# Reordering the squared sums, the query transposes and one key transpose in a fused two-layer attention and expert kernel

## Time and profile before

| | |
|---|---|
| time, median of 3 | 1135.2 us (1134.92 to 1140.46) |
| profiled execution | 1134.92 us, span 1133.2 us |
| PE busy | 1104.0 us, 97% |
| PE weight loads busy | 936.8 us, 83% |
| DVE busy | 938.3 us, 83% |
| ACT busy | 614.2 us, 54% |
| POOL busy | 552.4 us, 49% |
| granted TensorE clock | 0.9 or more in all 40 slices |
| attention stage, 120 to 700 us: DVE `k_junk<-q_rows` | x196, 102.8 us, mean 579 ns (277 min, 288 median, 1384 max) |

### The profile page before, as it was taken

How to read it: one execution, slowest core, us unless ns; L and a number is a source line. 1 busy time by engine, 2 the same in 40 slices (tenths; PEclk the granted TensorE clock), 3 DMA queues, 4 the chain that set the end, 5 groups by cost and what they waited for, 6 DMA issues and landing times.

```text
span 1133.2 us, 19582 instructions
## 1 busy us (share of the span) xinstructions
PE 1104.0 (97%) x6275; PEld 936.8 (83%) x6275; DVE 938.3 (83%) x2282; ACT 614.2 (54%) x1472; POOL 552.4 (49%) x473
## 2 busy tenths in 40 slices
PE   8899999999999999999999999989999999999998
PEld 8788888898888888889888888877888878687786
DVE  6879889989988998998998899899787768784355
ACT  5655566465566556656556645664544445434432
POOL 4435556566447555555654755543343203235542
PEclk9999999999999999999999999999999999999999
DMA  7034454454455446445445544450222212863316
GB/s 278 2 103 148 142 189 145 152 187 147 158 171 183 138 142 198 137 151 184 159 149 168 179 138 158 150 169 10 73 73 84 79 54 85 294 256 110 89 43 261
DMA packets 161643, 162.53 MB, mean 143 GB/s; under 512 B 12274, under 2 KB 118770, under 8 KB 161286
## 3 DMA queue, kind: packets, MB, share of 16 engines
q1 hardware_dynamic: 156054, 148.95, 40.1%
q0 software_dynamic: 3760, 8.40, 2.4%
q10 hardware_dynamic: 1728, 3.93, 0.9%
HBM read 106.71 MB, written 58.46 MB: 146 GB/s over the span
## 4 chain that ended last, share of the span: by engine, by line
PE 49%; DVE 30%; issue 10%; ACT 6%; POOL 4%; DMA 0%; DVEq 0%; ACTq 0%
PE bank L428 11%; PE bank L430 11%; PE bank L429 11%; DVE k_junk L1443 8%; PE bank L2563 5%; ACT probs L1058 4%; PE bank L2412 3%; DVE probs L1509 3%; DVE p_blocks L1495 3%; DVE row_max L1472 3%; PE bank L2575 2%; POOL k_rstd L761 2%; DVE k_junk L1415 2%; DVE q_blocks L1466 2%; POOL pt_lo L798 2%
## 5 line engine op out<-in xcount | busy, mean ns | idle before, releaser
L798 POOL TENSOR_TENSOR pt_lo<-p_back,pt_hi 128x512 fp32r<-128x512 f32 x118 | 156.1, 1333 | 239.5 <-ACT pt_hi L1047 239.4
L1058 ACT ACTIVATE probs<-bank,exp_bias,q_rstd 128x256 f32<-128x256 f32 x256 | 140.4, 558 | 60.4 <-DVE exp_bias L1480 60.0
L428 PE MATMUL bank<-wkv_hi,kv_src_lo 128*128 128x256 f32 x512 | 145.8, 285 | 0.2
L429 PE MATMUL bank<-wkv_lo,kv_src_hi 128*128 128x256 f32 x512 | 145.0, 283 | 0.0
L430 PE MATMUL bank<-wkv_hi,kv_src_hi 128*128 128x256 f32 x512 | 144.9, 283 | 0.0
L1495 DVE STREAM_TRANSPOSE p_blocks<-probs 128x512 f32<-128x512 f32 x118 | 124.2, 1091 | 2.0
L1443 DVE CUSTOM_DVE_ANT_0 k_junk<-q_rows 128x128 f32<-128x128 f32 x256 | 125.5, 545 | 0.1
L428 PE MATMUL bank<-wo_hi,o_lo 128*128 128x512 f32 x256 | 105.8, 413 | 9.4 <-DVE x_sb L1514 8.2
L1051 ACT ACTIVATE o_hi<-bank 128x512 fp32r<-128x512 f32 x64 | 38.1, 596 | 137.9 <-PE bank L430 137.9
L1472 DVE TENSOR_REDUCE row_max<-bank 128x2 f32<-128x512 f32 x128 | 84.6, 686 | 24.7 <-PE bank L430 22.5
L430 PE MATMUL bank<-wo_hi,o_hi 128*128 128x512 f32 x256 | 101.8, 398 | 0.0
(11 more groups left out here) (307 smaller groups left out, 3059.0 us busy)
## 6 DMA issues: line engine op xcount, KB each, us to landing
p_dram<-p_blocks SPq DMA_DIRECT2D x118, 256.0 KB, 2.0
p_back<-p_dram SPq DMA_DIRECT2D x118, 256.0 KB, 3.0
q_dram<-q_blocks SPq DMA_DIRECT2D x58, 256.0 KB, 3.8
q_back<-q_dram SPq DMA_DIRECT2D x58, 256.0 KB, 2.9
weights<-r_w SPq DMA_DIRECT2D x16, 768.0 KB, 9.5
wq_raw<-wq SPq DMA_DIRECT2D x28, 256.0 KB, 4.1
wo_raw<-wo SPq DMA_DIRECT2D x28, 256.0 KB, 3.8
wkv_raw<-wkv SPq DMA_DIRECT2D x14, 256.0 KB, 3.8
```

The costliest lines, as they stand in the source:

```text
L428: eng.matmul(out_ap, a_lo, b_hi, start=start, stop=False)
L429: eng.matmul(out_ap, a_hi, b_lo, start=False, stop=False)
L798: pool.tensor_tensor(pt_cols(pt_lo, c), back_rows(c), pt_cols(pt_hi, c).bitcast(F32), ALU.subtract)\
L1058: act.activation(probs[:, h, :], scores_ps[h // 2][:, (h % 2) * 256:(h % 2) * 256 + 256], ACT.Exp, bias=exp_bias[:, h:h + 1], scale=q_rstd ...
```

```diff
--- before.py
+++ after.py
@@ -1011,7 +1011,6 @@
                         act.wait_ge(q_turned, 2 * QUERY_TURNED)
                     elif pair > QUERY_TURNED:
                         act.wait_ge(q_blocks_ready, query_index(pair - 1, i) + 1)
-                        act.wait_ge(q_ss_ready, pair * 8 - 4 + 4 * i)
                     act.activation(q_rows[:, i, :], ps[i][:, :], ACT.Copy).then_inc(q_copied, 1)
 
             def q_high(pair, par, halves=range(2)):
@@ -1595,20 +1594,20 @@
                     ahead = pair_ahead(n)
                     if b % 2 == 0:
                         dve.wait_ge(q_rstd_ready, g * PAIRS + (b // 2 + 1))
+                        if ahead:
+                            q_norm(ahead, range(1, 2))
                     maxima(n)
                     if n == 2:
                         pt_low(n - 1)
                     bias_of(n, b)
                     if b % 2 == 0 and ahead:
+                        q_add(ahead)
                         turn_queries(ahead, 1)
                     queries_ahead = b % 2 == 1 and before_end(g, b, 1)
                     if n >= TURNED_FIRST + 2:
                         o_low(n - 2, n % 2)
                     if n >= 3:
                         add_y(n - 3, (b - 3) % NB)
-                    if b % 2 == 0 and ahead:
-                        q_norm(ahead, range(1, 2))
-                        q_add(ahead)
                     if queries_ahead:
                         for half in range(2):
                             v_low(next_pair, half, par)
@@ -1627,11 +1626,11 @@
                         for half in range(2):
                             q_low(next_pair, half, par)
                     if b % 2 == 1 and ahead:
-                        turn_queries(ahead, 0)
+                        q_norm(ahead, range(0, 1))
                     if n >= 5 and queries_ahead:
                         k_low(next_pair, par)
                     if b % 2 == 1 and ahead:
-                        q_norm(ahead, range(0, 1))
+                        turn_queries(ahead, 0)
 
                     if n == 0:
                         for half in range(2):
@@ -2328,12 +2327,10 @@
                         kv_half(ng, np_, 1)
                     if queries:
                         q_half(queries // PAIRS, queries % PAIRS, 1)
-                    if b % 2 == 1 and ahead and queries:
-                        turn_k(next_pair)
+                    if b % 2 == 1 and ahead:
+                        turn_k(g * PAIRS + (b // 2 + 1))
                     if n >= 2:
                         project_out((n - 2) // NB, (n - 2) % NB, range(0, 2))
-                    if b % 2 == 1 and ahead and not queries:
-                        turn_k(next_pair)
                     if n == 3:
                         turn_q(next_pair)
                     if n >= 2:
```

## The result

The changed kernel takes 1188.4 us (median, 1187.25 to 1189.33) against 1136.5 us for the kernel before: 4.5% slower, ratio 1.045 with a 95% interval of 1.042 to 1.0482. The 1136.5 us are the median of four executions of the kernel before; three of them gave the 1135.2 us. That is 52 us lost, where 17 us were forecast, and lies outside the range of 1128 to 1178 us.

A forecast was written before the change was run, and what follows sets the result against it. PE was taken to bound the attention stage, fed by DVE. Stalls of 48 us less 21 us for `q_var` and 10 us for `pt_lo` gave +17 us, 1152 us, with a range of 1128 to 1178 us.

The forecast's parts named there:

- the credit for an earlier `q_var`: Odd blocks: `q_var`, moved behind the bias, meets an idle POOL; 1 us forward per odd block, 21 us off three stalls.
- the sums of tile 1 put at next to nothing: Even blocks: the sums of tile 1 ahead of the maxima cost little where POOL is idle.
- The sums ahead of `k_low` stall the scores: Odd blocks: sums slowed by POOL delay `k_lo`, PE stands 3.3, 2.6 and 1 us; 6.9 us a group, 48 us.
- The 1 us given to the odd block without weights: Odd block where POOL prepares no weights: PE stalls 1 us ahead of the next scores.
- The credit of 10 us for `pt_lo`: PE's waits for `pt_lo`: the earlier `q_var` removes some 10 of 12.4 us.
- `turn_k`: The lone move of `turn_k`: worth under 1 us.
- The way to the other side: Odd chain early enough that sums finish before `k_lo` is wanted, no `pt_lo` waits: 1124 us; chance of over 0.5% faster 0.22.

## Why the prediction was wrong in size and right in direction

**The main cause.** DVE's sums of squares read two operands from SBUF and take 0.28 us each while POOL is idle, but up to 1.4 us while POOL is at work, for each waits until one POOL operation ends (in the trace after, all 89 sums of more than 1.2 us end 0.14 to 0.16 us behind one). The change put such a set of four ahead of two things that PE waits for: in the odd blocks `k_low`, without which the next scores can't start, and in the even blocks the maxima, `o_low` and `add_y`, behind which the output projection waits. In the three blocks of a group where POOL prepares weights, PE then stood 1.6, 3.4 and 2.9 us, and its clock fell behind the two long stalls. With most of POOL's work on the weights left out of both kernels, the gap between them went from 51.9 to 11.8 us. The two parts of the change were also measured one by one: with the sums of tile 0 ahead of `k_low` alone (the odd part) the kernel took 1164.6 us, with the sums of tile 1 ahead of the maxima alone (the even part) 1170.1 us, against 1134.3 us of the kernel before in the same runs.

**The sum by blocks.** Of the 7.42 us that one steady group lost, the two stalls ahead of the scores are 6.2 us, the block in which POOL does `wo_lo` is 1.65 us, and the low clock is 2.7 us (what the two blocks behind the stalls took above a block that nothing holds). Against that stand 3.2 us of short waits that the kernel before had in such a group and this one has no more. The forecast came to 2.4 us a group. Three steps of it failed: the credit for an earlier `q_var`, the sums of tile 1 put at next to nothing, and the clock, which was left out.

**The sums ahead of `k_low` stall the scores: right, and close in size.** The forecast said 3.3 us where POOL does `wkv_lo` and 2.6 us where it does `wq_lo`; the trace has 2.9 and 3.4 us, 13 such stalls and 41 us in all (7 times 3.4 and 6 times 2.9). The 1 us given to the odd block without weights wasn't there: that block takes 11.54 us, which is PE's own time. So 48 us before any credit, and 41 us measured.

**The credit of 21 us for an earlier `q_var`: wrong.** `q_var`, the small addition behind the sums, did get shorter, as forecast: before, 18 of the 32 took 1.13 to 1.17 us, and after the change none takes more than 0.17 us. That saves DVE 17.7 us in all, less than the three times 1 us a group that the forecast took off. But the stalls ahead of the scores lost nothing by it: with the odd part alone, where `q_var` still takes 1.13 us, they are 2.9 us each in the steady groups, and in the changed kernel 3.4 and 2.9 us. What DVE saved it more than gave back where it scales the probabilities. The line of the page before:

```profile
L1509 DVE TENSOR_SCALAR probs<-probs,row_inv 128x256 f32<-128x256 f32 x256 | 78.7, 369 | 2.3
```

Those 256 operations cost 105.2 us after the change, 26.5 us more. Of them 31 take more than 0.7 us, each beside a `pt_lo` of POOL; before it was 5. With the odd part alone, where the maxima and so the exponentials weren't moved, it is 2, and they cost 75.9 us. That this is what used up the credit fits the numbers, but was not tested by itself.

**"The sums of tile 1 ahead of the maxima cost little where POOL is idle": wrong.** By itself that move loses 36 us. The output projection waits for `add_y`, which stands behind the maxima on DVE; the trace of the kernel before showed PE waiting 5.2 us in six places for just that, so there was no slack:

```profile
PE bank L428 <- DVE x_sb L1514: 5.2, 6, 0.9
```

With the even part alone PE stood 3.4 us there in each group, and 1.5 us in the block with `wo_lo`, where all four sums of tile 1 meet POOL. In the full change the first of these is hidden behind the stall ahead of the scores, and the block with `wo_lo` stays, 1.65 us a group; so the parts (36 and 30 us) don't add up to 52.

**The credit of 10 us for `pt_lo`: the size came true, the reason isn't borne out.** PE's weight loads waited 12.4 us for `pt_lo` between 120 and 700 us before, and after the change no such wait is left. But with the odd part alone, where `q_var` is as slow as before, it is gone too. A PE that has stood for `k_lo` comes later to everything behind it, and then finds `pt_lo` ready: a short wait was swallowed by longer ones, and that the size matched is luck. The waits of the same weight loads for `o_lo` grew from 6.2 to 9.5 us in that stretch.

**The clock: not in the sum at all.** PE was busy 15.5 us longer with the same matmuls. Behind the stalls of about 3 us the granted clock was 0.50, so 1.2 instead of 2.4 GHz, and 256-column matmuls started each 0.21 us instead of 0.12. With 24 spare matmuls in each of these stalls, DVE left as it was, the mean clock was 0.998 and the kernel took 1178.0 us, 10.4 us less. The Trainium skill, "TensorE: Matmul & The Clock Gate", section "What's actually happening", says that the array's clock has these two levels and that recent activity sets them; the trace agrees, with 0.50 and 1.00.

**`turn_k`** moved in one block only, n = 61: PE waits 4.0 us for `v_lo` there, and no longer the 3.0 us for `add_y` that it had before the projection next to it. The block takes 11.60 us instead of 10.90, and 11.83 instead of 10.37 where most of POOL's work on the weights is left out of both kernels. So by the traces the move costs 1.5 us at most; it wasn't run by itself.

**The way to the other side** (1124 us, if the odd chain moves forward far enough) never came near: with POOL's work whole, every run with either part is 2.7% to 4.5% slower than the kernel before.

## What to carry to other kernels

An operation moved ahead of a wait costs what it takes at its new place, next to what the other engines do there, not what it took at the old one; look at its minimum and maximum, and at what runs beside the longest ones. Follow every consumer behind the new place on the same queue, and take as given that a consumer for which the bottleneck engine already waits has no slack. Credits need a path of their own: a saving on a busy queue counts only if nothing on the way to the waiting engine takes it back. Two late spots on one queue can be paid for once: the two parts lost 36 and 30 us alone and 52 us together.

## What the hardware showed that was not expected

- A 128x128 sum of squares on DVE took 0.28 us beside an idle POOL and up to 1.38 us beside POOL's subtractions, and where POOL had no gap one such sum ended 0.15 us behind each POOL operation: four in a row took 5.1 us. POOL's own operations hardly grew (1333 ns mean for `pt_lo` before, 1361 ns after). The Trainium skill, "SBUF — State Buffer", section "Who interferes with whom", says that a DVE instruction with two SBUF inputs contends with a GpSimd instruction that reads SBUF, and that the one which is issued first blocks the other. The trace agrees: 0.28 against 1.37 us.
- Two operations that read one tensor only showed it too: the 128x8 `tensor_scalar` of `q_var` took 0.16 us or 1.14 us, and the 128x256 one that scales the probabilities 0.34 us or up to 1.39 us, all those of the latter over 0.7 us beside POOL's `pt_lo`.
- In the changed kernel the clock fell behind each of the 13 stalls of 2.9 or 3.4 us and then was 0.50 over the next matmuls, although they came without a gap. In the kernel before it fell once inside the attention stage, behind its one wait of 3.2 us (in block 61), and behind none of the waits of 1.9 us or less. The length of a stall alone doesn't decide it: with the odd part alone 3 of 12 stalls of 2.8 us or more had no such stretch behind them, one of 2.90 us among them, while one of 2.91 us had it. What does decide it stays open.
- Filling a stall pays only in part: with the clock kept up, PE came sooner to the next late `k_lo`, and the block ahead of it grew from 14.40 to 15.61 us.
